# Queries, values and denominators moved to ScalarE and GpSimd, and a later output projection, in a fused attention and feed-forward block

## The edit

The normalization of the queries goes from VectorE to ScalarE, as scale times x plus a shift; GpSimd computes the shift with two more small operations for each group of four batches. ScalarE does the queries at the start of its step, ahead of the exponentials. The sums of values and the denominators are copied out of PSUM by ScalarE into a double buffer; VectorE takes the reciprocal from there, and GpSimd forms the product. On TensorE the output projection goes behind the second pair of scores, and VectorE adds its result behind the second pair of maxima. The diff without allocations:

```diff
...
                 pool.wait_ge(s_var, n + 1)
                 nc.gpsimd.tensor_tensor(rstd[:], veps[:], minus_half[:], ALU.pow).then_inc(s_rstd, 1)
                 if n == 0:
-                    pool.wait_ge(s_row, 1)
+                    pool.wait_ge(s_chain, 1)
                 pool.wait_ge(s_rstd, n + 1)
                 wait(pool, s_qn, TG * (n - 1))
-                nc.gpsimd.tensor_tensor(rstd_ok[:, ring], rstd[:], row_ok[:].broadcast_to([128, TG]), ALU.mult
-                                        ).then_inc(s_rstd_ok, 1)
+                nc.gpsimd.tensor_tensor(rstd_ok[:, ring], rstd[:], row_ok[:].broadcast_to([128, TG]), ALU.mult)
+                nc.gpsimd.tensor_tensor(rstd_neg[:], rstd[:], row_bad[:].broadcast_to([128, TG]), ALU.mult
+                                        ).then_inc(s_rstd_neg, 1)
+                pool.wait_ge(s_rstd_neg, n + 1)
+                nc.gpsimd.tensor_tensor(shift[:, ring], mv[:, ring, 0], rstd_neg[:], ALU.mult).then_inc(s_shift, 1)
             def first_halves(b, h):
...
                     ).then_inc(s_vx, 1)
                 if batch(i - EXP_LATE):
                     first_halves(i - EXP_LATE, 1)
+                if batch(i - VALUES_LATE):
+                    b = i - VALUES_LATE
+                    pool.wait_ge(s_rden, b + 1)
+                    wait(pool, s_proj, b)
+                    nc.gpsimd.tensor_tensor(on[:], av[b % 2][:, 0], rden[:], ALU.mult).then_inc(s_on, 1)
                 if i > 0 and batch(i + BIAS_AHEAD):
                     b = i + BIAS_AHEAD
                     pool.wait_ge(s_qn, b + 1)
...
                 act.wait_ge(s_wT_pe, 2)
                 nc.scalar.activation(w2T[:].rearrange("p t e -> p (t e)"), pT[:], ACT.Copy).then_inc(s_w2T, 1)
+            def queries(b):
+                at = b % RING
+                act.wait_ge(s_shift, b // TG + 1)
+                wait(act, s_TQ, b // TG)
+                nc.scalar.activation(q[:, b % TG], X[:, b], ACT.Identity, bias=shift[:, at:at + 1],
+                                     scale=rstd_ok[:, at:at + 1]).then_inc(s_qn, 1)
+
+            def copied_values(b):
+
+                act.wait_ge(s_av, b + 1)
+                wait(act, s_on, b - 1)
+                nc.scalar.activation(av[b % 2][:].rearrange("p n q -> p (n q)"), pAV[:, 0:2 * SQ], ACT.Copy
+                                     ).then_inc(s_avc, 1)
+
             def step(i):
+                for b in q_of(i):
+                    queries(b)
                 if batch(i - EXP_LATE):
                     exponentials(i - EXP_LATE, 0)
                     exponentials(i - EXP_LATE, 1)
+                if batch(i - VALUES_LATE):
+                    copied_values(i - VALUES_LATE)
                 if i == 1:
                     w_out_and_fast()
                 if i == 3:
...
                     wait(act, s_sq, HB * (n - 1) + j + 1)
                     nc.scalar.activation(r[:, j], pH[j], ACT.Relu).then_inc(s_relu, 1)
+            for b in range(TG):
+                queries(b)
             rounded_keys(0)
             transposed_queries(0)
             for i in range(LAST_STEP + 1):
...
                 dve.wait_ge(s_stats, b + 1)
                 nc.vector.bn_aggr(mv[:, b % RING], stats[:, b % TG]).then_inc(s_aggr, 1)
-            def queries(b):
-                at = b % RING
-                dve.wait_ge(s_rstd_ok, b // TG + 1)
-                wait(dve, s_TQ, b // TG)
-                nc.vector.tensor_scalar(q[:, b % TG], X[:, b], mv[:, at, 0:1], rstd_ok[:, at:at + 1], ALU.subtract,
-                                        ALU.mult).then_inc(s_qn, 1)
-
             def expanded_keys(n):
                 if n == 0:
...
                     maxima(i, 1)
                 for b in stats_of(i):
                     statistics(b)
+                if batch(i):
+                    maxima(i, 2)
+                    maxima(i, 3)
                 if batch(i - PROJECT_LATE):
                     b = i - PROJECT_LATE
                     dve.wait_ge(s_xb, b + 1)
                     dve.wait_ge(s_proj, b + 1)
                     nc.vector.tensor_tensor(X[:, b], pT[:, 0:D], X[:, b], ALU.add).then_inc(s_x1, 1)
-                if batch(i):
-                    maxima(i, 2)
-                    maxima(i, 3)
                 for b in stats_of(i):
                     aggregate(b)
                 if batch(i - VALUES_LATE):
                     b = i - VALUES_LATE
-                    dve.wait_ge(s_av, b + 1)
+                    dve.wait_ge(s_avc, b + 1)
                     wait(dve, s_on, b)
-                    nc.vector.reciprocal(rden[:], pAV[:, SQ:2 * SQ]).then_inc(s_rden, 1)
-                    dve.wait_ge(s_rden, b + 1)
-                    wait(dve, s_proj, b)
-                    nc.vector.tensor_tensor(on[:], pAV[:, 0:SQ], rden[:], ALU.mult).then_inc(s_on, 1)
-                for b in q_of(i):
-                    queries(b)
+                    nc.vector.reciprocal(rden[:], av[b % 2][:, 1]).then_inc(s_rden, 1)
                 if keys_of(i) is not None:
                     expanded_keys(keys_of(i))
...
             dve.wait_ge(s_keep, 1)
             nc.vector.tensor_reduce(row_ok[:], keep[:], AX.X, ALU.max).then_inc(s_row, 1)
             dve.wait_ge(s_row, 1)
+            nc.vector.tensor_scalar(row_bad[:], row_ok[:], -1.0, None, ALU.mult)
             link(nc.vector.tensor_scalar(row_neg[:], row_ok[:], -NEG, None, ALU.mult))
             nc.vector.memset(mask_add[:, PAD_ROW:PAD_ROW + 1], NEG)
             first = 0
...
             for b in range(TG):
                 aggregate(b)
             expanded_keys(0)
-            for b in range(TG):
-                queries(b)
             for b in range(TG, 2 * TG):
                 statistics(b)
             for b in range(TG, 2 * TG):
...
                 pe.wait_ge(s_vx, b + 1)
                 pe.wait_ge(s_exp, HALVES * (b + 1))
-                wait(pe, s_on, b)
+                wait(pe, s_avc, b)
                 for j in range(NJ):
                     for g in range(GROUPS):
                         nc.tensor.matmul(pAV[g * GD:(g + 1) * GD, 0:SQ], vx[b % 2][:, j, g], PT[b % 2][:, g, j],
...
                     if i == EXP_LATE:
                         pe.wait_ge(s_sel, 16)
                     mask_and_maximum(i - EXP_LATE)
+                if batch(i):
+                    scores(i, (2, 3))
                 if batch(i - PROJECT_LATE):
                     b = i - PROJECT_LATE
                     pe.wait_ge(s_on, b + 1)
                     transposed_bank_is_read(i - 1)
                     wait(pe, s_x1, b)
                     nc.tensor.matmul(pT[:, 0:D], on[:], woT[:], start=True, stop=True).then_inc(s_proj, 1)
-                if batch(i):
-                    scores(i, (2, 3))
                 if batch(i - VALUES_LATE):
                     values(i - VALUES_LATE)
                 if i in (1, 3, 5, 7, 13, 17) or keys_of(i) is not None or queries_of(i) is not None:
...
             hidden(0, range(3, HB))
             pe.wait_ge(s_x1, B)
             group_transposes(1, pT[:])
-            pe.wait_ge(s_on, B)
+            pe.wait_ge(s_avc, B)
             project(0)
             with pe.Fori(1, NG - 1) as n:
                 hidden(n)
```

More of the change, by code:

```diff
@@ L104, in flamingo_kernel @@
         rstd_ok = sb("rstd_ok", [128, RING])
+        row_bad = sb("row_bad", [128, 1])
+        rstd_neg = sb("rstd_neg", [128, TG])
+        shift = sb("shift", [128, RING])
         q = sb("q", [128, TG, D])
@@ L114, in flamingo_kernel @@
         vx = [sb(f"vx{p}", [JR, NJ, GROUPS, GD]) for p in range(2)]
+        av = [sb(f"av{p}", [128, 2, SQ]) for p in range(2)]
         rden = sb("rden", [128, SQ])
@@ L176, in flamingo_kernel @@
         s_rstd = sem("s_rstd")
-        s_rstd_ok = sem("s_rstd_ok")
+        s_rstd_neg = sem("s_rstd_neg")
+        s_shift = sem("s_shift")
+        s_avc = sem("s_avc")
         s_qn = sem("s_qn")
```

## What the kernel has to compute

```python
# x: (32, 128, 128), ctx: (32, 77, 128)
q = layernorm(x)                                        # (x - mean) / sqrt(var + 1e-5)
energy = einsum('nqhd,nkhd->nhqk', heads(q), heads(ctx))
energy = where(mask == 0, -1e20, energy)
attn = softmax(energy / sqrt(128), axis=3)
x = x + tanh(g_xattn) * (einsum('nhql,nlhd->nqhd', attn, heads(ctx)) @ w_out.T + b_out)
h = bitlinear(layernorm(x), w_fc) + gate * (layernorm(x) @ v.T @ fast_b.T @ u.T)
x = x + tanh(g_ffn) * bitlinear(relu(h) ** 2, w_proj)
```

## Where the time went without the edit

| what | value |
|---|---|
| time, median of 3 runs | 250.51 us (247.66 to 251.41) |
| the profiled execution, its time and span | 251.65 us, 249.8 us |
| TensorE matmuls busy | 227.0 us (91%) |
| VectorE busy | 186.8 us (75%) |
| GpSimd busy | 117.8 us (47%) |
| ScalarE busy | 104.8 us (42%) |
| chain that ended last, by engine | TensorE 75%, VectorE 15%, issue 5% |

### Profiler output for the unedited kernel

How to read it: one execution, slowest core, us unless ns; L and a number is a source line. 1 busy time by engine, 2 the same in 40 slices (tenths; PEclk the granted TensorE clock), 3 DMA queues, 4 the chain that set the end, 5 groups by cost and what they waited for, 6 DMA issues and landing times.

```text
span 249.8 us, 8183 instructions
## 1 busy us (share of the span) xinstructions
PE 227.0 (91%) x3219; PEld 159.9 (64%) x3219; DVE 186.8 (75%) x504; ACT 104.8 (42%) x176; POOL 117.8 (47%) x175
## 2 busy tenths in 40 slices
PE   0279999999969999999999999998999999999995
PEld 0235667566646667767767776775676668776665
DVE  6566469886895888797797787687769877778733
ACT  3314354643342626545536526534352433344420
POOL 3235546553990897475675655665641111110100
PEclk9999999999985999999999999999999999999999
DMA  4966578765510000000000000000000110111111
GB/s 106 250 117 120 122 169 207 129 99 119 114 26 0 3 3 3 4 0 3 3 3 4 3 4 3 3 4 3 3 3 1 42 42 7 35 42 42 42 45 42
DMA packets 22347, 12.28 MB, mean 49 GB/s; under 512 B 1882, under 2 KB 21546, under 8 KB 22314
## 3 DMA queue, kind: packets, MB, share of 16 engines
q1 hardware_dynamic: 21930, 11.71, 21.4%
q10 hardware_dynamic: 288, 0.11, 0.3%
q0 software_dynamic: 96, 0.00, 0.0%
HBM read 9.71 MB, written 2.10 MB: 47 GB/s over the span
## 4 chain that ended last, share of the span: by engine, by line
PE 75%; DVE 15%; issue 5%; DMA 2%; ACT 1%; SPq 0%; DVEq 0%; ACTq 0%
PE pAV L943 11%; PE pAV L869 11%; PE pS L833 8%; PE pST L847 8%; PE pST L857 7%; PE pAV L874 6%; PE pS L935 6%; PE pS L837 6%; PE pST L935 5%; DVE rden L633 5%; DVE nmax L609 4%; PE pT L894 2%; DVE KX L599 2%; DMA C<-in_ctx_dram 2%; PE pT L790 2%
## 5 line engine op out<-in xcount | busy, mean ns | idle before, releaser
L330 POOL TENSOR_TENSOR PT<-PT 104x256 f32<-104x256 f32 x64 | 46.4, 726 | 66.0 <-ACT PT L444 65.6
L609 DVE TENSOR_REDUCE nmax<-pS 128x4 bf16<-128x312 f32 x128 | 55.7, 476 | 20.8 <-PE pS L837 18.8
L444 ACT ACTIVATE PT<-pST 104x768 f32<-104x768 f32 x64 | 48.3, 807 | 37.3 <-PE pST L857 37.3
L633 DVE RECIPROCAL rden<-pAV 128x128 f32<-128x128 f32 x32 | 30.6, 957 | 12.6 <-PE pAV L874 12.6
L833 PE MATMUL pS<-keysel,maskq 128*128 128x312 bf16 x128 | 32.3, 317 | 7.5 <-DVE nmax L609 4.7
L343 POOL TENSOR_TENSOR vx<-CV,headv 104x384 f32<-104x384 f32 x32 | 32.1, 1002 | 0.0
L847 PE MATMUL pST<-QT,KX 32*104 32x128 f32 x768 | 31.5, 296 | 0.0
L869 PE MATMUL pAV<-PT,vx 104*32 104x128 f32 x768 | 28.5, 283 | 0.0
L943 PE MATMUL pAV<-w2T,r 128*128 128x128 f32 x240 | 28.4, 275 | 0.0
L857 PE MATMUL pST<-maskmax,selb 128*128 128x128 bf16 x384 | 28.4, 226 | 0.0
L501 ACT ACTIVATE maskmax<-pS 16x128 bf16<-16x128 bf16 x32 | 8.4, 264 | 46.7 <-PE pS L922 46.6
(11 more groups left out here) (109 smaller groups left out, 289.6 us busy)
## 6 DMA issues: line engine op xcount, KB each, us to landing
out_dram<-X SPq DMA_DIRECT2D x7, 256.0 KB, 2.3
CV<-in_ctx_dram SPq DMA_DIRECT2D x8, 208.0 KB
CV<-in_ctx_dram SPq DMA_DIRECT2D x8, 156.0 KB
CV<-in_ctx_dram SPq DMA_DIRECT2D x4, 200.0 KB
X<-in_x_dram SPq DMA_DIRECT2D x1, 768.0 KB, 6.6
C<-in_ctx_dram SPq DMA_DIRECT2D x1, 616.0 KB
CV<-in_ctx_dram SPq DMA_DIRECT2D x4, 150.0 KB
C<-in_ctx_dram SPq DMA_DIRECT2D x1, 462.0 KB
```

The source lines that it names most:

```text
L330: nc.gpsimd.tensor_tensor(PT2[b % 2][:, pair], PT[b % 2][:, pair, 0], PT[b % 2][:, pair, 1], ALU.add).then_inc(s_PT2, 1)
L444: nc.scalar.activation(PT[b % 2][:, pair].rearrange("r g j q -> r g (j q)"), st[0:JR, pair, 0:NJ * SQ], ACT.Exp, scale=float(D) ** -0.5).t ...
L609: nc.vector.tensor_reduce(nmax[:, g * GH:(g + 1) * GH], pS[g % 2][:, 0:GK].rearrange("p (j v k) -> p v j k", j=NJ, k=KJ), AX.XY, ALU.max, ...
L633: nc.vector.reciprocal(rden[:], pAV[:, SQ:2 * SQ]).then_inc(s_rden, 1)
```

## Measured

The edit cost 13.6% of the run time.

| | before | changed |
|---|---|---|
| time, median | 250.62 us (4 runs, 247.66 to 251.41) | 283.62 us (4 runs, 281.88 to 285.46) |
| ratio | | 1.136 (95% interval 1.1225 to 1.15) |
| profiled execution: time, span | 251.65, 249.8 us | 284.40, 282.5 us |
| mean granted clock of TensorE, share of full speed | 0.986 | 0.934 |

The change costs 33.0 us. The page of the changed kernel: busy time by engine, then the granted clock in 40 slices of the span, then groups (busy, mean ns, idle before and what ended most of it).

A forecast was written before the change was run, and what follows sets the result against it. TensorE was taken to bound the attention loop: 250.5 + 10.8 (six stalls) + 5.6 (later projection) - 4 (VectorE's relief) = 262.9 us; forecast 262.5, range 256 to 268 us.

The forecast's parts named there:

- the wait: ScalarE's query awaits the transposes, delaying exponentials and TensorE's next transposed scores: some 1.8 us lost, six times, 10.8 us.
- the later projection: TensorE's output projection behind the second pair of scores no longer fills waiting time: about 0.2 us in some 28 steps, 5.6 us.
- its six places: Attention loop steps with the first query of each group of four, batches 8, 12, ... 28: six stalls.
- VectorE's relief: TensorE's weight loads of the scores waited 11.0 us for maxima; with less on VectorE, 4 us of that goes.
- the 0.26 taken from a plain copy of 128 columns: ScalarE's query at the start of a wait step: about 0.26 us, followed by both exponentials (1.51 us).

## Review

### Why the time rose by 33 us where 12 were forecast

**The main cause** is one wait: ScalarE's first query of each group of four waits, at the head of its step, until TensorE has transposed the four slots of q near the end of that step, and the exponentials stand behind it in ScalarE's list. With eight slots of q instead of four, which takes this wait away and leaves every list as it is, the changed kernel takes 259.5 us instead of 283.6: 24.1 of the 33.0 us. The rest, in the order in which kernels with parts of the change add up: queries on ScalarE without the wait give 6.8 us (from 250.45, the time before beside most of these runs, to 243.6), the copies and GpSimd's product take 6.4 (to 250.0), the later projection takes 9.6 (to 259.5), the wait 24.1 (to 283.6).

**Direction and places were right, the prices were not.** The prediction named the wait, its six places and the projection put behind the second pair, and expected a slower kernel. It gave 262.5 us and a range up to 268; the time is 283.6. Against its sum of 262.9 us the wait came 13.3 us dearer, the later projection 4.0 us dearer, and VectorE's relief, less what the copies cost, 3.6 us smaller.

**The wait: the idle time was nearly right, its price was not.** The prediction took 1.8 us six times, 10.8 us. TensorE idled 2.02 us six times, 12.1 us. The query took 0.49 us, not the 0.26 taken from a plain copy of 128 columns. The Trainium skill (ScalarE: Activation LUTs, What ACT_TABLE_LOAD costs) says that each operand of one value per partition adds about 93 ns to an activation, by an estimate from that figure 0.19 us for the query's two (scale and bias). The trace is near that: the query took 0.23 us more than the copy.

The step that failed is the next one: that TensorE's idle time is all that a wait costs. It was priced at 10.8 us and costs 24.1. Two things follow the idle time.

- *The clock.* Behind the wait TensorE runs at the lower level: 0.50 in the stretch from 143.4 to 145.1 us, with the 12 matmuls that add mask and maxima in 1.46 us instead of 0.84. So it was behind all six waits of the changed kernel. With the wait filled by 30 unused matmuls the transposed scores started no earlier, the clock stood at 1.00 behind all six, and the kernel took 278.3 us, so 5.3 us of the 33 are clock behind the waits. The Trainium skill (TensorE: Matmul & The Clock Gate, What's actually happening) says that "the default state is throttled, and activity releases the throttle"; the trace agrees in that activity in the wait kept the higher level. Not every such wait brings the fall: with the queries moved alone the same idle of 2.02 us was followed by 0.50 behind two of the six waits (as from 123.4 to 125.0 us) and by 1.00 behind the other four (as from 99.9 to 102.0 us).
- *The wait travels.* In the changed kernel VectorE's reciprocal reads the copy that ScalarE makes behind its exponentials, so VectorE idles with ScalarE, and what stands behind the reciprocal in its list comes late. In step 7 (counted from one start of the transposed scores to the next, right behind the second of the six waits) VectorE also compares the feed-forward weights, and there it shows (start, duration, engine, line, idle before):

```profile
59.35 0.95 DVE L660 RECIPROCAL rden<-av 128x128 f32<-128x128 f32 x1 [3.33 <-ACT av L505]
60.22 0.69 DVE L592 TENSOR_SCALAR tern_d<-wfc_n,half 128x128 f32<-128x128 f32 x1
...
62.19 0.72 POOL L339 TENSOR_TENSOR PT<-PT 104x256 f32<-104x256 f32 x1 [0.56 <-ACT PT L458]
62.23 0.77 DVE L592 TENSOR_SCALAR tern_d<-wfc_n,half 128x128 f32<-128x128 f32 x1
62.87 0.99 POOL L352 TENSOR_TENSOR vx<-CV,headv 104x384 f32<-104x384 f32 x1
62.92 1.03 DVE L593 TENSOR_SCALAR tern<-wfc_n,half 128x128 f32<-128x128 f32 x1
...
63.87 0.86 DVE L636 TENSOR_REDUCE nmax<-pS 128x4 bf16<-128x312 f32 x2
...
64.39 0.10 PEld L854 LDWEIGHTS pS<-keysel,maskq 128*128 128x128 bf16 x1 [2.75 <-DVE nmax L636]
```

The comparisons of the weights start at 60.22 us, behind a reciprocal that waited 3.33 us. The last two run beside GpSimd's work and take 0.77 and 1.03 us, where those without such company take 0.28; all eight take 3.7 us, against 2.0 with eight slots. The maxima come so late that TensorE idles another 2.75 us and then runs slowly again (the values' 24 matmuls in 1.51 us instead of 0.86): the step takes 11.66 us, against 6.83 with eight slots.

The late reciprocal alone does not do this. In one execution with the wait kept and only the projection put back (265.1 us) it waited 3.12 us as well, but GpSimd's work began 3.45 us behind its start instead of 2.84, the comparisons were done by then, TensorE idled 0.39 us, and the step took 7.35 us. By these traces, what made step 7 dear is that VectorE's late work met GpSimd's.

The idle time of 12.1 us, the 5.3 us of clock (the fill left step 7 as long as it was) and the 4.8 us of this step make 22.2 of the 24.1 us. With only the queries moved, where the reciprocal reads PSUM itself, the wait costs 13.1 us (256.7, one run, against 243.6 us) instead of 24.1. Two differences are seen: step 7 took 6.95 us there, and the clock fell behind four waits fewer, by an estimate from the step behind a wait with and without the fill (5.89 and 4.65 us) up to 5 us. How much of that the copies cause, how much the later projection, and how much the clock's chance in a single run, is not shown: with the projection back in its place and the wait kept, the time scattered from 265 to 280 us.

**The later projection: mis-sized.** The prediction put the projection's move behind the second pair at 0.2 us in 28 steps, 5.6 us. It costs 9.6 us (259.5 with it late, 250.0 with it in its old place, both with eight slots). A plain step grows from 4.28 to 4.65 us, 0.37: the second pair starts hardly earlier, as it waits for the first two maxima either way, and the projection's whole 0.42 us (161.35 to 161.77 us) comes on top.

**The relief of VectorE: nearly a wash.** The prediction gave it 4 us. The queries alone, with eight slots, are worth 6.8 us. The other half of the relief, the product moved to GpSimd and the copies to ScalarE, takes 6.4 us back: the projection then waits 6.5 us in five steps for GpSimd's product, a cost that the prediction did not count. TensorE's wait for maxima, from which the 4 us were to come, did shrink from 11.0 to 6.8 us with eight slots and the projection in its old place; with the late projection it is 18.8 us, and 20.3 in the full change.

### What to carry to other kernels

A wait is priced by what stands behind it in the same engine's list and by who waits for that engine in turn, not by the idle time that it opens; a new consumer of the waiting engine (here the copy that VectorE reads) can spread it. When work moves to the head of another engine's list, look for buffers whose release comes late in the same step: four more slots of q made 24.1 us of difference here, and with the queries alone a slower kernel (256.7 us, one run) became a faster one than before (243.6 us). Work of TensorE that fills a wait for another engine is free where it stands and costs nearly its full length elsewhere: here 0.37 us a step for a projection of 0.42 us.

### What the runs showed of the hardware

Unused matmuls in a wait kept the clock. In the changed kernel it fell to 0.50 behind all six idle times of 2.02 us; with 30 unused matmuls in each it stood at 1.00 behind all six, and the kernel took 5.3 us less of 283.6. With the queries moved alone, the same idle of 2.02 us was followed by 0.50 behind two waits of one execution and by 1.00 behind the other four, so that this part of a wait's price can't be read from one place of a trace.

A 128x128 comparison on VectorE took 0.28 us by itself and 0.77 and 1.03 us beside GpSimd's products in the changed kernel.
